# Three schedule entries of the second cross attention: scores one slot later, one value projection and the normalisation one slot earlier

### Which function is being tuned?

```python
xn = layer_norm(x, g1, b1)            # x: the context, 128 tokens
ln_lat = layer_norm(latents, g2, b2)  # latents: the state, 128 tokens
q = ln_lat @ Wq
kv = jnp.concatenate([xn, ln_lat], axis=1) @ Wkv      # 256 keys
k, v = jnp.split(kv, 2, axis=-1)
weight = einsum('bhld,bhnd->bhln', q * scale, k * scale)
weight = jnp.where(full_mask, weight, neg)
weight = softmax(weight)
out = einsum('bhln,bhnd->bhld', weight, v) ... @ Wout
x = layernorm(x + out)
```

### What does the change do?

Three entries of the tables: the scores of an `h64m` pair are issued five slots ahead of its even unit and not six, so that they stand in the odd slots, directly ahead of the value products of an older pair. In the first six batches the projection `v1` moves one slot earlier. The normalisation after the attention comes five slots behind the last unit and not six (the entry for `all` is 5). What each instruction computes, and how many there are, stays as it was.

```diff
 EARLY
-    "h64m": [... ("v0", 4, "act"), ("v2", 3, "dve"), ("v1", 2, "act"), ("v3", 1, "dve")],
+    "h64m": [... ("v0", 4, "act"), ("v2", 3, "dve"), ("v1", 3, "act"), ("v3", 1, "dve")],
 LEAD
-    "scores": {"all": 3, "h8": 6, "h8p": 6, "h8r": 6, "moe": 6, "h64c": 4, "h64m": 6, "ffn": 4},
+    "scores": {"all": 3, "h8": 6, "h8p": 6, "h8r": 6, "moe": 6, "h64c": 4, "h64m": 5, "ffn": 4},
 REST
-    "normalise": {"all": 5, "mqa": 3, "h8": 4, "moe": 6, "h64c": 3, "h64m": 6, "ffn": 6, "down": 7},
+    "normalise": {"all": 5, "mqa": 3, "h8": 4, "moe": 6, "h64c": 3, "ffn": 6, "down": 7},
```

More of the change, by code:

```diff
@@ L39 @@
     "h64c": [("q0", 7, "act"), ("k0", 6, "act"), ("q1", 5, "act"), ("k1", 4, "act"), ("v0", 3, "act"), ("v1", 2, "act")],
-    "h64m": [("q0", 10, "act"), ("k0", 9, "dve"), ("k1", 8, "act"), ("q1", 7, "dve"), ("k2", 6, "act"), ("k3", 5, "dve"), ("v0", 4, "act"), ("v2", 3, "dve"), ("v1", 2, "act"), ("v3", 1, "dve")],
+    "h64m": [("q0", 10, "act"), ("k0", 9, "dve"), ("k1", 8, "act"), ("q1", 7, "dve"), ("k2", 6, "act"), ("k3", 5, "dve"), ("v0", 4, "act"), ("v2", 3, "dve"), ("v1", 3, "act"), ("v3", 1, "dve")],
     "ffn": [],
```

### Where does the old version spend its time?

One profiled execution on the slowest core, in us unless ns is written; L12 is line 12 of the kernel. 1 busy time (PEld: TensorE's weight loads), 2 busy tenths in 40 slices (PEclk: granted clock), 3 DMA queues, 4 the chain that ended last, 5 costly groups with the idle time before them and its releaser, 6 DMA issues. The chain is left out here.

```text
span 1752.2 us, 42254 instructions
## 1 busy us (share of the span) xinstructions
PE 1640.3 (94%) x14878; PEld 1216.3 (69%) x14925; DVE 1405.5 (80%) x4155; ACT 1218.3 (70%) x4793; POOL 737.1 (42%) x926
## 2 busy tenths in 40 slices
PE   8999999999899898789999999788888999999998
PEld 7886568999755565236668888556555677777777
DVE  6877887777889988998867888698899776777775
ACT  4557997666699998128984444386798766777775
POOL 2235881000266886017761111011677433444455
PEclk9999999999967999889999999989999999999999
DMA  9001000000000000000000000214000000111110
GB/s 296 1 1 39 2 2 1 2 1 2 2 2 2 2 2 1 1 1 2 2 1 2 2 2 2 93 48 192 1 1 2 1 1 13 49 49 50 51 36 26
DMA packets 16001, 43.28 MB, mean 25 GB/s; under 512 B 5680, under 2 KB 9008, under 8 KB 13872
## 3 DMA queue, kind: packets, MB, share of 16 engines
q1 hardware_dynamic: 15792, 40.58, 6.6%
HBM read 29.04 MB, written 11.53 MB: 23 GB/s over the span
## 5 line engine op out<-in xcount | busy, mean ns | idle before, releaser
L1837 POOL TENSOR_TENSOR a_probs<-a_probs,a_rinv 128x512 f32<-128x512 f32 (+1 forms) x288 | 272.2, 947 | 170.3 <-DVE a_rinv L1670 166.4
L1450 ACT ACTIVATE a_probs<-bank,a_negmax 128x128 f32<-128x128 f32 x896 | 326.7, 440 | 19.3 <-DVE a_negmax L1635 14.2
L1837 POOL TENSOR_TENSOR c_probs<-c_probs,c_rinv 128x512 f32<-128x512 f32 x192 | 200.1, 1043 | 202.4 <-DVE c_rinv L1670 199.2
L1450 ACT ACTIVATION_READ_ACCUMULATOR a_probs<-bank,a_negmax 128x1 f32 x896 | 241.7, 281 | 0.0
L1873 POOL TENSOR_TENSOR a_rstd<-a_ve,neg_half 128x1 f32<-128x1 f32 x128 | 70.3, 549 | 351.3 <-DVE a_ve L1728 350.2
L1244 PEld LDWEIGHTS bank<-const,a_probs 128*128 128x128 f32 x1024 | 117.8, 146 | 112.7 <-issue 95.3
L1244 PE MATMUL bank<-const,a_probs 128*128 128x128 f32 x1024 | 177.3, 293 | 0.4 <-DVE a_r L1709 0.4
L1477 ACT ACTIVATE c_probs_t<-bank 128x512 f32<-128x512 f32 x176 | 105.5, 600 | 86.2 <-PE bank L1244 84.1
L1639 DVE TENSOR_REDUCE a_negmax<-bank 128x4 f32<-128x512 f32 x192 | 130.0, 679 | 16.8 <-PE bank L1215 16.6
L1226 PE MATMUL bank<-state_t,w_L_ffn 128*128 128x128 f32 x1024 | 136.1, 276 | 0.0
L1677 DVE COPY a_probs_t<-bank 128x512 f32<-128x512 f32 (+1 forms) x192 | 118.3, 616 | 15.4 <-PE bank L1244 15.0
(11 more groups left out here) (286 smaller groups left out, 4317.2 us busy)
## 6 DMA issues: line engine op xcount, KB each, us to landing
space<-kept_halves SPq DMA_DIRECT2D x20, 512.0 KB, 4.4
kept_halves<-stage SPq DMA_DIRECT2D x6, 1024.0 KB, 4.3
w_L_ffn<-in_L_ffn SPq DMA_DIRECT2D x1, 3184.0 KB, 22.3
w_L_xattn<-in_L_xattn SPq DMA_DIRECT2D x1, 2050.0 KB, 9.6
kept_halves<-xq SPq DMA_DIRECT2D x2, 1024.0 KB, 4.1
kept_halves<-xqt SPq DMA_DIRECT2D x2, 1024.0 KB, 4.3
w_L_xattn<-in_L_xattn SPq DMA_DIRECT2D x1, 1536.0 KB, 8.4
ctx_t<-in_ctxT SPq DMA_DIRECT2D x1, 1024.0 KB, 12.5
```

The lines of the kernel that those rows point to most:

```text
L1450: op = act.activation(p, bank_of("scores", n)[:, j * width:(j + 1) * width], ACT.Exp, scale=-1.0 if plan.masked_by_dve(s) else 1.0, bias=n ...
L1837: pool.tensor_tensor(p, p, along(rinv[:, n % PB, 0:heads], wide(kind) // heads), ALU.mult).then_inc(sems["norm_done"], 1)
```

### What were the times without the change?

| | us |
|---|---|
| median of 3 executions | 1757.18 |
| lowest, highest | 1756.68, 1761.47 |
| the profiled execution | 1754.07 |
| its span | 1752.2 |
| TensorE busy in the span | 1640.3 (94%) |
| VectorE busy | 1405.5 (80%) |
| ScalarE busy | 1218.3 (70%) |
| GpSimd busy | 737.1 (42%) |

### What happened to the run time?

New time over old: 0.9954, so close to no change.

| | before | after |
|---|---|---|
| median, us | 1757.18 | 1750.08 |
| lowest to highest of 7 runs | 1754.65 to 1761.47 | 1746.36 to 1752.75 |
| the profiled execution | 1754.07 | 1746.36 |
| its span | 1752.2 | 1744.5 |

The ratio is 0.9954 (95% interval 0.9942 to 0.9966), which is 6 to 10 us less: faster.

What follows compares the result with a forecast made beforehand. The prediction took TensorE to bound the kernel where the change acts. Last ten batches 2.4 us gained to 1.2 lost, first six 0.7 lost, perhaps a few tenths of idle time: 1 us or so gained, 1755.8 us, range 1749 to 1762.

Steps and rivals of the forecast that it cites:

- That TensorE bounds the stretch: Last ten batches: TensorE busy for all of 40 us, first six 39.33; time can come only from order costs or waits.
- What the order costs: TensorE, each change between ways of using the array: scores about 0.08 us more, transposes 0.09, value products 0.04.
- transposes in the even slot: TensorE, transposes now ahead of scores instead of value products: 0.09 us saved, but up to 0.09 may be paid again.
- the step from rows to columns: TensorE, scores directly ahead of value products: not free, 0.11 us more for 16 row-split matmuls, as in the earlier cross attention.
- The term of a pair: TensorE, pair of units: 0.17 - 0.11 - (0 to 0.09), +0.06 to -0.03 us; 40 pairs give 2.4 gained to 1.2 lost.
- The first six batches: A projection stood ahead of the value products there, so 24 pairs lose some 0.03 us each, 0.7 us.
- The sum: Whole kernel: 1 us or so to the good; a few tenths of TensorE's 0.67 us idle in 40 may go too.
- The rival of 1749 us: Whole kernel: 1749 us if the step from row-split to column-split matmuls were free; no separate chance given.
- no new wait would end up on TensorE: TensorE: no new wait; transposes sharing one bank are 1.5 us apart, and ScalarE's copy takes 0.6.
- the strongest danger: ScalarE, at 76%, reaches the transposes' copy 0.15 us late in each of 64 pairs: near 1766 us; slower overall 0.19.
- The maximum in the same slot as its scores: VectorE's maximum follows the scores in the same slot, but the transposes come five slots later: no new wait on TensorE.
- The earlier normalisation: Normalisation after the attention, issued earlier: off TensorE's path; no size given.

### Why was the prediction right in its range and too small in its sum?

The main cause of the measured gain is the order of TensorE's matmuls in this attention. Before, each pair of slots went twice from full matmuls to split ones (once to the scores, split by rows, once to the value products, split by columns) and twice back; now both kinds stand side by side and it goes once. With the scores moved alone, the order of every other engine kept, nine batches took 176.88 us where they had taken 182.10, exactly as with the whole change, and the kernel 1751.79 us against 1758.21 of before. That is 7.06 us from the first output product to the last, of the 9.22 of the whole change. With the whole change but the transposes put between scores and value products, on the same slots and banks, the gain was gone: 20.81 us for a batch, and 1768.4 us.

- **That TensorE bounds the stretch, so that only its order or its waits could bring time**: right. It was busy for all of a 40 us stretch before and after.
- **What the order costs**: the step that failed. The prediction had the right kind of cost, but took its plain price from four transposes that stand behind value products: 0.50 us, doubled to 0.98 to 1.00 for eight matmuls. Those transposes already pay for the way back from split work. Between full groups four take 0.44 us, and eight matmuls of a projection 0.89. So a projection's 0.99 us ahead of scores looked like its plain price, and the change from projection to scores, which the new order saves, stood in the sum at nothing. It is worth 0.10 us of the 0.14 that a pair gains (4.16 to 4.02 us). The other terms were near: transposes in the even slot went from 0.58 us ahead of value products to 0.54 ahead of scores, where a gain of 0 to 0.09 was forecast, and the scores kept their 1.07 us, where the step from rows to columns was to make them 0.03 longer. The term of a pair was forecast at +0.06 to -0.03 us and measured 0.14, which is 0.58 us in a batch. For ten batches the prediction had 2.4 us gained to 1.2 lost; nine intervals gave 5.22.
- **The first six batches**: a loss of 0.7 us was forecast; three intervals gave 3.54 us back. The price left out is the same one: a projection stood ahead of value products at 0.96 us, and takes 0.86 ahead of transposes. With the scores moved alone a batch went from 24.25 to 23.86 us. Most of the rest is the turn: it had waited for the bank from which ScalarE was still to copy the value projection `v1`, and 1.45 us between the starts of projection and turn became 0.90. With `v1` and the normalisation moved alone, a batch took 23.63 us. The prediction did not see this wait. The 0.67 us of idle time from which it allowed a few tenths are another one, of a single output product for VectorE near 1385 us, and it is still there after the change.
- **The sum**: its own terms give between 1.7 us gained and 1.9 lost, so "1 us or so to the good" and the 1.4 us of the forecast (1757.18 to 1755.8) don't follow from them. That the range of 1749 to 1762 holds 1750.08 is owed to its width and not to the sum. A gain of over 0.3%, which is what came, had a chance of 0.25.
- **The rival of 1749 us, if the step from rows to columns were free**: its figure was nearly met, by luck. It needed scores that get shorter, and they took 1.07 us before and after; the gain came from the projection ahead of them.
- **That no new wait would end up on TensorE**: right for the copies of the transposes; one late turn waits 0.65 us for VectorE, and there is the wait of the last item below. ScalarE's copy, named as the strongest danger, was early enough: transposes an odd and an even slot apart are 1.39 us apart now (a little under the 1.5 forecast), and the copy takes 0.6. The danger itself is real. With the value products a slot sooner instead, transposes met directly in the one bank, TensorE waited 0.69 us there, and the kernel took 1786.03 us.
- **The maximum in the same slot as its scores**: right. VectorE's waits for scores rose from 3.0 to 21.2 us in the whole kernel, and of that at most the one wait of 0.65 us was passed on.
- **The earlier normalisation**: called off TensorE's path. It was run only together with `v1`; both together took 1.68 us off the stretch, and its own share of that stays open. Behind the stretch the two cost 0.59 us, as TensorE waits 0.75 us for VectorE in the feed-forward layer; `v1`, moved in the first six batches only, can hardly reach so far, so there the step most likely failed.

The Trainium skill, TensorEngine Tiling (Array Packing), Key Properties, says that "Changing tiling mode (not just tile) drains the TensorE". The trace agrees as far as it shows: full to split costs the group ahead 0.10 us, split back to full 0.01 to 0.18, and at each such change the weights are no longer loaded ahead of the first matmul. By the same rule the step from row-split to column-split is a change too. The trace bears that out: the scores take 1.07 us ahead of either, and the value products' weights are not loaded ahead behind scores either. So a pair had four changes of mode, the one from projection to scores among them, and has three now.

### What carries over to other kernels?

Where TensorE is the bound, count the changes of array mode in one period of the schedule, and put row-split and column-split work side by side. Take the price of a group from start to start, for the same group with a neighbour of the same mode and of another; one sequence alone doesn't show which part of it is plain work. Then look at what the new order puts next to each other: two groups that share one PSUM bank, made neighbours, took 3.2 us of a batch, where the mode changes were worth 0.6.

### What did the runs show of the hardware?

- The price of going from full to split matmuls appears in the group ahead: a projection of eight matmul records takes 0.89 us ahead of full work and 0.98 to 0.99 ahead of split work, two 512-wide ones 0.86 and 0.96, and four transposes 0.44 and 0.53, or 0.49 and 0.59 when split work stands ahead of them.
- The price of the way back depends on what comes first: 0.01 to 0.06 us if it is transposes (0.49 us where full work on either side gave 0.43 to 0.48), 0.10 to 0.18 if it is a projection. The reason for that difference isn't shown by any run here.
- Between transposes and a projection behind them the weights are loaded from 0.10 to 0.11 us ahead of the first matmul. At a step to split matmuls, back from them, or from row-split to column-split ones, the load and the first matmul start within 0.01 us of each other. The scores take 1.06 to 1.07 us whether full or column-split matmuls follow.
- None of this is idle time in the profile. TensorE was 40.00 of 40 us busy with the slower order and with the faster one.
